# VectorE takes TensorE's gathered rows earlier: four chunks of them ahead of a wait at the start of each pass, and three chunks ahead in the loop

## The edit

In each attention pass VectorE takes the picks of chunks 0 to 3 before `fill(0)`, where it took those of chunks 0 and 1 after it. In the loop it takes the picks of chunk v+3 around the sums of chunk v, where it took those of v+2. ScalarE makes the one-hots four chunks ahead, not three, with one more chunk of them at the opening, and SyncE loads keys for five chunks at the opening and five ahead in the loop. The loops of ScalarE and SyncE end one round earlier, and that round is written out.

```diff
--- before.py
+++ after.py
@@ -624,9 +624,9 @@
                 if step == 3:
                     eng.wait_ge(D["xst"], 16 * NN)
                     rows_to_blocks(table_x)
-                for x in range(NB if step < 3 else 3):
+                for x in range(NB + 1 if step < 3 else 3):
                     if step < 3:
-                        load_sel(step, 0, x)
+                        load_sel(step, x // NB, x % NB)
                     else:
                         load_sel_x(x, x)
                 for u in range(NN):
@@ -645,8 +645,9 @@
 
                 def steps(i, k):
                     v = i * NB + k
+                    if not isinstance(i, int) or v + 5 < NC:
+                        load_sel(layer, i + (k + 5) // NB, (k + 5) % NB)
                     if not isinstance(i, int) or i + 1 < NI:
-                        load_sel(layer, i + 1, k)
                         load_idx(layer, v + layer * NC if isinstance(v, int) else v + (layer * NC), v + NB, k)
                     else:
                         load_idx(layer + 1, v + layer * NC, k, k)
@@ -666,8 +667,9 @@
                         if k % 2:
                             fill_x(i * 2 + k // 2)
                 four(0)
-                with eng.Fori(1, NI - 1) as i:
+                with eng.Fori(1, NI - 2) as i:
                     four(i)
+                four(NI - 2)
                 four(NI - 1)
             node(3)
 
@@ -1141,24 +1143,24 @@
                     left = NC - (i * NB + k) if isinstance(i, int) else NC
                     if left > 1:
                         exps(*ahead(i, k, 1))
-                    if left > 3:
-                        hots(*ahead(i, k, 3))
-                    if left > 4:
-                        keys_in(*ahead(i, k, 4))
+                    if left > 4 and not (isinstance(i, int) and i + k == 0):
+                        hots(*ahead(i, k, 4))
+                    if left > 5:
+                        keys_in(*ahead(i, k, 5))
 
                 halves(layer)
-                for x in range(3):
-                    keys_in(0, x)
-                    hots(0, x)
-                keys_in(0, 3)
+                for x in range(NB + 1):
+                    keys_in(x // NB, x % NB)
+                    hots(x // NB, x % NB)
                 exps(0, 0)
                 for k in range(NB):
                     chunk(0, k)
-                with eng.Fori(1, NI - 1) as i:
+                with eng.Fori(1, NI - 2) as i:
                     for k in range(NB):
                         chunk(i, k)
-                for k in range(NB):
-                    chunk(NI - 1, k)
+                for i in (NI - 2, NI - 1):
+                    for k in range(NB):
+                        chunk(i, k)
             node(3)
 
             def rs(v, b):
@@ -1655,20 +1657,21 @@
                 def chunk(i, k):
                     left = NC - (i * NB + k) if isinstance(i, int) else NC
                     one = (i + (k + 1) // NB, (k + 1) % NB)
-                    two = (i + (k + 2) // NB, (k + 2) % NB)
+                    three = (i + (k + 3) // NB, (k + 3) % NB)
+                    more = left > 3 and not (isinstance(i, int) and i + k == 0)
                     if left > 1:
                         logits(*one)
-                    if left > 2:
-                        picked(*two, 0, 2)
+                    if more:
+                        picked(*three, 0, 2)
                     sums(i, k)
-                    if left > 2:
-                        picked(*two, 2, SA)
+                    if more:
+                        picked(*three, 2, SA)
 
                 halves(layer)
                 fresh()
+                for k in range(NB):
+                    picked(0, k, 0, SA)
                 fill(0)
-                for k in range(2):
-                    picked(0, k, 0, SA)
                 logits(0, 0)
                 for k in range(NB):
                     chunk(0, k)
```

## The computation

```python
h = (x @ W.T).reshape(n, heads, ch)
a_s = (h * att_s[None]).sum(-1)
a_d = (h * att_d[None]).sum(-1)
logits = leaky_relu(a_s[src] + a_d[dst], neg_slope)
m = segment_max(logits, dst, num_segments=n)
ex = exp(logits - m[dst])
denom = segment_sum(ex, dst, num_segments=n)
alpha = ex / (denom[dst] + 1e-16)
out = segment_sum(alpha[:, :, None] * h[src], dst, num_segments=n)
return out.reshape(n, heads * ch) + bias
```

## The kernel as it stood

| | before |
|---|---|
| time, median of three | 12777.61 us |
| the profiled execution's own time | 12777.38 us |
| its span | 12775.6 us |
| TensorE busy | 11734.9 us (92%) |
| VectorE busy | 8520.4 us (67%) |
| ScalarE busy | 8130.6 us (64%) |
| GpSimd busy | 9101.9 us (71%) |
| chain that ended last | PE 90%, POOL 6%, issue 2% |
| mean granted TensorE clock | 0.962 |

### Its profile

The page is one execution under the profiler, slowest core; times in us unless marked ns, Lnnn a source line. Parts: engine busy times, 40 slices in busy tenths (PEclk is TensorE's granted clock), DMA queues, the critical chain, the costliest instruction groups (busy, mean ns, idle before and its releaser), DMA issues.

```text
span 12775.6 us, 207272 instructions
## 1 busy us (share of the span) xinstructions
PE 11734.9 (92%) x55055; PEld 10281.8 (80%) x55055; DVE 8520.4 (67%) x16145; ACT 8130.6 (64%) x11412; POOL 9101.9 (71%) x9608
## 2 busy tenths in 40 slices
PE   3999999996599999999489999999939999999995
PEld 2999999996599999999379999999827777777774
DVE  6666666665466666666356666666627777777777
ACT  4777777774477777777357777777626666666663
POOL 6777777776777777777677777777677777777776
PEclk8999999998799999999699999999969999999997
DMA  3334433442232233322122223232224444444442
GB/s 97 94 95 94 93 93 93 95 96 68 49 58 56 56 56 56 57 57 56 36 56 56 56 56 57 57 56 56 53 71 109 108 108 108 109 108 109 109 108 64
DMA packets 875717, 979.36 MB, mean 77 GB/s; under 512 B 332166, under 2 KB 654132, under 8 KB 875380
## 3 DMA queue, kind: packets, MB, share of 16 engines
q1 hardware_dynamic: 539524, 728.33, 22.0%
q0 software_dynamic: 307888, 198.91, 10.9%
q10 hardware_dynamic: 28224, 51.21, 1.1%
HBM read 624.17 MB, written 353.40 MB: 77 GB/s over the span
## 4 chain that ended last, share of the span: by engine, by line
PE 90%; POOL 6%; issue 2%; DVE 1%; ACT 1%; DMA 1%; SPq 0%; POOLq 0%; DVEq 0%; ACTq 0%
PE bank L936 63%; PE bank L933 11%; PE wide L936 7%; PE bank L977 3%; POOL nodebuf L763 3%; POOL aux L773 2%; PE bank L968 1%; PE wide L968 1%; PE wide L933 1%; POOL auxx L773 1%; PE bank L926 0%; ACT x_nm L1021 0%; PE wide L971 0%; PE bank L971 0%; DMA gat<-aux 0%
## 5 line engine op out<-in xcount | busy, mean ns | idle before, releaser
L832 POOL DMA_INDIRECT g<-table,idx x6435 | 6089.9, 946 | 2352.2 <-issue 2240.5
L936 PE MATMUL bank<-tab,oh 128*128 128x448 f32 x35280 | 7671.4, 366 | 0.0
L936 PEld LDWEIGHTS bank<-tab,oh 128*128 128x128 f32 x35280 | 6640.8, 188 | 641.5
L1111 ACT ACTIVATE oh<-nodebuf 128x896 fp32r<-128x896 bf16 x2940 | 2721.7, 947 | 2531.8 <-PE bank L936 2491.4
L1104 ACT ACTIVATE nodebuf<-nodebuf,key_at 128x640 bf16<-128x640 f16 (+1 forms) x5488 | 3890.3, 789 | 29.5 <-DMA nodebuf<-keys_m 2.8
L1603 DVE TENSOR_REDUCE g<-bank 128x32 f32<-128x480 f32 x2940 | 1901.7, 649 | 2299.9 <-PE bank L936 2299.9
L832 POOL DMA_INDIRECT g<-tablex,idx x2341 | 2209.1, 944 | 881.6 <-issue 648.5
L933 PE MATMUL bank<-tab,oh 128*128 128x480 f32 x5880 | 1768.5, 382 | 297.5 <-DVE g L1603 236.7
L933 PEld LDWEIGHTS bank<-tab,oh 128*128 128x128 f32 x5880 | 1106.1, 188 | 392.1 <-issue 279.4
L936 PE MATMUL bank<-tab,oh_x 128*128 128x448 f32 x4704 | 1023.3, 366 | 0.0
L936 PE MATMUL wide<-tab,oh_x 128*128 128x448 f32 x4704 | 1021.8, 366 | 0.0
(11 more groups left out here) (305 smaller groups left out, 8055.0 us busy)
## 6 DMA issues: line engine op xcount, KB each, us to landing
state<-o_sb SPq DMA_DIRECT2D x585, 288.0 KB
g<-table,idx POOLq DMA_INDIRECT x6435
auxx<-wide SPq DMA_DIRECT2D x97, 1056.0 KB
xd_in<-auxx SPq DMA_DIRECT2D x194, 512.0 KB
nodebuf<-keys_g SPq DMA_DIRECT2D x588, 160.0 KB
nodebuf<-keys_g SPq DMA_DIRECT2D x588, 150.0 KB
xe_t<-in_edge_attr SPq DMA_DIRECT2D x196, 256.0 KB
vmax<-o_sb ACTq DMA_DIRECT2D x194, 256.0 KB
```

What stands on the lines that cost most here:

```text
L832: eng.indirect_dma_start(o, None, t[:, :], bass.IndirectOffsetOnAxis(ap=idx[k][:, j:j + 1], axis=0)).then_inc(e_g[k][j // (W // 2)], 16)
L936: last = eng.matmul(o[:, 0:FR], hot[:, b, at], tab[:, a, b * FR:(b + 1) * FR], start=False, stop=(b == LB - 1 and a == 1))
L1111: eng.activation(hot[:, :, at], far[:, :, at], ACT.Relu, scale=-2.0, bias=1.0).then_inc(E["oh"], 1)
```

## On the chip

New time over old: 0.9959, so close to no change.

The changed kernel took 12725.52 us, the median of eight runs (12722.68 to 12729.6), against 12777.22 us of before in eight runs (12775.2 to 12783.13): a ratio of 0.9959, 95% interval 0.9949 to 0.997, or 52 us less. The profiled execution has a span of 12723.2 us.

A forecast was written before the change was run, and what follows sets the result against it. The prediction took TensorE to bound the loop; opening gains of 40 + 18 + 18 us less 21 for longer pass ends made 55 us gained, giving 12723 us, with 12685 to 12765 in 8 of 10 cases.

The forecast's parts named there:

- Reordering alone wins nothing per chunk: In the loop, GpSimd's eleven gathers need 14.2 us at most, just under five picks' 14.39, so the gain must come from openings.
- my way to end slower: In the loop, gathers might set the pace, each of 585 chunks losing 0.15 us: about 12810 us; slower by over 0.2%: 0.06.
- 40 us for TensorE, restart near 281: First pass's opening: VectorE reaches chunk 4's picks near 281 us; TensorE has 25 picks, not 10: 43 us less 3.
- 18 us each, as the next picks wait for the gathers: Second and third openings: gathers begin only after the scatter; TensorE is 7 picks ahead, 21 us, less 3 for restarting.
- 7 us more behind the last pick of each pass: End of each pass: VectorE has one chunk more of logits and sums after TensorE's last pick, about 7 us, three times.
- The sum by pass: Whole kernel: opening gains of 40, 18 and 18 us, less 21 for the three pass ends, make 55 us gained.
- A restart at half clock costs some 3 us: At TensorE's restart in each opening: 15 matmuls took 5.73 us against 3.0 at full clock, costing some 3 us.

## Afterwards

### Why the prediction was right

The prediction was 12723 us; the kernel took 12725.5. Main cause of the gain: TensorE makes 25 picks (a pick is 14 matmuls that fetch one column of rows) while VectorE waits for `a_d` at the start of each pass, not 5 (350 matmuls against 70), and the loop behind is bound by TensorE. That is shown by what happens without it: with the wait put back ahead of all picks, and everything else of the change kept, the kernel took 12817.5 us, 38 us more than the 12779.05 of the kernel before in the same comparison; with two chunks of picks taken ahead of the wait and the loop untouched it took 12755.75, 23 us less.

- "Reordering alone wins nothing per chunk" held. TensorE was busy for all of 2550 us in the middle of the second pass in both traces, with 12397 and 12398 matmuls. I had bounded GpSimd's gathers by 14.2 us a chunk; its rows in the second opening show one every 1.25 us, 13.75 a chunk, so there was more slack than I gave it, and my way to end slower (gathers setting the pace) had less ground.
- First pass, "40 us for TensorE, restart near 281". It restarted at 281.29 us, and the last pick of the pass came 40.8 us earlier, counted from the start of `fill(0)` (2774.57 against 2815.38 us). VectorE didn't wait for gathers there; it was busy for 19.48 of the 20 us from 270 to 290.
- Second and third pass, "18 us each, as the next picks wait for the gathers". The second pass's last pick came 16.2 us earlier (2799.51 against 2815.76), the third's 15.6 (2799.76 against 2815.40). The size was off by 2 us; the mechanism is shown by the kernel that left out 18 gathers in each of these openings: TensorE restarted 21.4 us sooner after the first gather, and the passes were 22.0 and 23.3 us shorter. A part of the 2 us is ScalarE: VectorE's picks that free the banks began at 3359.30, TensorE at 3361.09, when the one-hot that it waits for came; and TensorE stood once more for a one-hot, for 0.61 us at 3407.36 in the second pass and for 0.98 us at 6487.03 in the third. The sum had no term for either.
- "7 us more behind the last pick of each pass": 6.55 us in all three. With the last chunk's picks alone taken later again, the passes were 5.7, 4.4 and 5.2 us shorter; the rest didn't come back, since VectorE then reaches these picks later than TensorE does.
- The sum by pass was 33, 11 and 11 us; measured 34.3, 9.7 and 9.1. The first pass's 1.3 us more and the others' 3.2 less cancel in part, which brings the total nearer than the terms are.
- "A restart at half clock costs some 3 us". The first pick of the restart in the first pass began at 281.29 us, 5.44 us before the next (286.73), where 2.88 is the pace: 2.6 us. In the other two passes it was 5.19 and 4.95 us: 2.3 and 2.1. The Trainium skill, page TensorE: Matmul & The Clock Gate, part 1, puts it as "the default state is throttled, and activity releases the throttle"; the trace agrees, with a granted clock of 0.50 (1.2 GHz) while TensorE stood between 3310 and 3350 us, and 1.00 (2.4 GHz) from 3370 on.

What stays open is a spread of some 9 us behind the third pass, in code that no kernel here changed: from the last sums to the end the profiled runs took 3512.0, 3511.8, 3518.0, 3515.7, 3520.0 and 3521.1 us (before, after, two chunks ahead of the wait, the wait ahead of all, last picks later, fewer gathers). Some 5 us of it build up along the edge network: from TensorE's 981st to its 10,781st matmul on one-hots there it is 2780.1 or 2780.2 us before, after and with the wait ahead of all, and 2784.8 or 2784.9 in the other three. The cause is open. The spread blurs the medians, and so the passes are compared by their own lengths.

### What to carry to other kernels

When the bounding engine stands idle in a wait that isn't its own, look for the in-order engine that stops it there, and put that engine's unblocking work ahead of the wait. Then price not the hole but what the bounding engine has to wait for next: here 20 picks (58 us) could be moved, and 34, 10 and 9 us were left: in the first pass because of VectorE's own work ahead of the next picks, in the other two because GpSimd's gathers had only just begun, and in all three because of the longer end of the pass. A deeper lookahead has a bill at the end of each pass: one more stage of the follower's work lies behind the leader's last item.

### What the runs showed of the hardware

A short stall can be dearer than its length. In the kernel with three chunks ahead and the wait ahead of all picks, TensorE had worked without a break and then stood for 3.88, 3.85 and 3.85 us in the three passes. The next pick took 5.45, 5.45 and 4.36 us instead of 2.88, so the stalls cost 6.5, 6.4 and 5.3 us; at the first the granted clock was 0.81 and 0.85 in the two windows of 10 us, after 1.00. A stall of 0.61 us, at 3407.36 in the second pass of the changed kernel, left the clock at 1.00.

GpSimd's gathers are slowed beside VectorE's `fill` scans. GpSimd's timeline of the changed kernel, second opening:

```profile
3315.22 0.95 POOL L834 DMA_INDIRECT g<-table,idx  x1 [0.31 <-issue]
3316.47 1.68 POOL L834 DMA_INDIRECT g<-table,idx  x1 [0.30 <-issue]
3318.45 1.44 POOL L834 DMA_INDIRECT g<-table,idx  x1 [0.30 <-issue]
3320.19 0.94 POOL L834 DMA_INDIRECT g<-table,idx  x1 [0.30 <-issue]
```

VectorE's `fill` is two scans there, 3.59 us together from 3315.54. The gathers of 3316.47 and 3318.45 took 1.68 and 1.44 us, the others 0.94 or 0.95, and each of the two ended some 0.75 us behind the end of a scan. In the whole trace of the changed kernel 22 of the 8776 gathers took over 1.1 us, and all of them lie so, two beside each of eleven fills, which cost GpSimd 0.9 to 1.9 us a fill.

The Trainium skill, page SBUF — State Buffer, section "SBUF: two separate sides", calls the port pair of VectorE and GpSimd "an exclusive lock, not a bandwidth split", and says that a VectorE operation with two SBUF inputs takes it against a GpSimd operation that reads SBUF. The trace agrees for these scans: both of their inputs are in SBUF, as are a gather's indices, while beside the scan L1650, of 1.36 us and with one input in PSUM, no gather took over 0.97 us. VectorE's instructions of 0.19 to 0.24 us with both inputs in SBUF had no such gather beside them either (none over 1.0 us). That the lock is the cause was not tested.
